# Row statistics of twelve of the sixteen tiles of each mixture of experts, taken in the stage in front of it

### What is the reference?

```python
x = x + attn_a(_layernorm(x), ...)   # 16 heads of 16, causal
x = x + ffn(_layernorm(x), ...)      # mixture of experts
x = x + attn_b(_layernorm(x), ...)   # state space layer with a feed-forward of width 1024
x = x + ffn(_layernorm(x), ...)      # the same mixture again

def _layernorm(x, axis=-1, eps=1e-05):
    m = jnp.mean(x, axis=axis, keepdims=True)
    v = jnp.var(x, axis=axis, keepdims=True)
    return (x - m) / jnp.sqrt(v + eps)

def _moe(x, Wg, W1, W3, W2, sw1, sw3, sw2):        # E = 8, H = 352, capacity C = 256
    probs = jax.nn.softmax(xt @ Wg, axis=-1)
    eidx = jnp.argmax(probs, axis=-1)
    ...                                             # each row to its expert, up to C rows
    h = silu(einsum(xd, W1)) * einsum(xd, W3)
    out = take(einsum(h, W2), ...) * gate
    shared = silu(xt @ sw1) * (xt @ sw3) @ sw2
    return out + shared
```

### Which lines change?

The statistics of tiles 0 to 11 are taken before each mixture begins, in buffers that both mixtures share; inside the mixture only the last four tiles are left, after `hidden(dve, 0, 0)`. `normalize(0)` to `normalize(2)` wait for no power any more, `normalize(1)` stands ahead of `turned(0)` and `normalize(2)` directly behind it, and the opening transposes go from 40 to 22.

```diff
+class NextNorm:
+    def row(self, dve, X, t):
+        dve.bn_stats(self.stats[:, t, :], X[:, t, :]).then_inc(self.done, 1)
+    def finish(self, dve):
+        n, s, done = self.n, self.stats, self.done
+        tot, dif, m2, q, m2e = (self.tmp[:, i, :] for i in range(5))
+        dve.wait_ge(done, n)
+        dve.tensor_tensor(tot, s[:, :, 1], s[:, :, 4], ALU.add).then_inc(done, 1)
...
+        dve.wait_ge(done, n + 6)
+        dve.tensor_tensor(self.ve[:, 0:n], q, m2e, ALU.add).then_inc(done, 1)
+    def power(self, pool, nhalf):
+        pool.wait_ge(self.done, self.n + 7)
+        pool.tensor_tensor(self.rstd[:, 0:self.n], self.ve[:, 0:self.n], nhalf, ALU.pow).then_inc(self.ready, 1)
...
 # attention, step s of batch b on VectorE
+                    if b == B - 1 and s in (10, 12, 13):
+                        if s == 10:
+                            misc.wait_emptied(dve, m_emptied, f"wo{b - 1}_1")
+                        for t in range(TB):
+                            after.row(dve, X, TB * (10, 12, 13).index(s) + t)
+                    if b == B - 1 and s == 14:
+                        after.finish(dve)
...
 # mixture, GpSimd
-                for part, (lo, hi) in enumerate(((0, TB), (TB, TILES))):
-                    pool.wait_ge(stat, LN_AT[part] + 7)
-                    pool.tensor_tensor(rstd[:, lo:hi], ve[:, lo:hi], nhalf[:, lo:hi], ALU.pow).then_inc(rstd_ready, 1)
+                pool.wait_ge(stat, TB + 7)
+                pool.tensor_tensor(rstd[:, LAST_ROW], ve[:, LAST_ROW], nhalf[:, LAST_ROW], ALU.pow).then_inc(rstd_ready, 1)
...
 # mixture, VectorE
                 def normalize(b):
-                    dve.wait_ge(rstd_ready, 1 if b == 0 else 2)
+                    if b == B - 1:
+                        dve.wait_ge(rstd_ready, 1)
...
-                statistics(0)
-                variances(0)
-                statistics(1)
                 normalize(0)
-                statistics(2)
+                normalize(1)
                 dve.wait_ge(wg_high, 1)
...
                 turned(0)
-                statistics(3)
-                variances(1)
+                normalize(2)
                 hidden(dve, 0, 0)
-                normalize(1)
+                last_statistics()
                 hidden(dve, 0, 1)
                 turned(1)
-                normalize(2)
                 hidden(dve, 0, 2)
...
 # mixture, TensorE
-                throwaway(40)
+                throwaway(22)
                 turn(0)
...
 # state space stage, VectorE, beside step p of the last batch's feed-forward
+                def next_norm(p):
+                    if p == 1:
+                        dve.wait_ge(added, AHEAD + 2 * (B - 1))
+                    if 1 <= p <= TILES - TB:
+                        after.row(dve, X, p - 1)
+                    if p == TILES - TB + 2:
+                        after.finish(dve)
```

More of the change, by code:

```diff
@@ L143, in run, with __init__, begin @@
         dve.tensor_tensor(self.ve[:, :], q, m2e, ALU.add).then_inc(done, 1)
+class NextNorm:
+    def __init__(self, m):
+        self.mean, self.ve, self.rstd = (m.sb(f"next_{n}", [P, TILES]) for n in ("mean", "ve", "rstd"))
+    def begin(self, m):
+        self.n = TILES - TB
+        self.stats, self.tmp = m.sb("next_stats", [P, self.n, 6]), m.sb("next_tmp", [P, 5, self.n])
+        self.done, self.ready = m.sem("next_done"), m.sem("next_ready")
+    def row(self, dve, X, t):
[5 more added lines that the diff above has]
+        dve.tensor_tensor(tot, s[:, :, 1], s[:, :, 4], ALU.add).then_inc(done, 1)
+        dve.tensor_tensor(dif, s[:, :, 1], s[:, :, 4], ALU.subtract).then_inc(done, 1)
+        dve.tensor_tensor(m2, s[:, :, 2], s[:, :, 5], ALU.add).then_inc(done, 1)
+        dve.wait_ge(done, n + 3)
+        dve.tensor_scalar(self.mean[:, 0:n], tot, 0.5, None, ALU.mult).then_inc(done, 1)
+        dve.scalar_tensor_tensor(q, dif, 0.25, dif, ALU.mult, ALU.mult).then_inc(done, 1)
+        dve.tensor_scalar(m2e, m2, 1.0 / D, EPS, ALU.mult, ALU.add).then_inc(done, 1)
+        dve.wait_ge(done, n + 6)
[3 more added lines that the diff above has]
+        pool.tensor_tensor(self.rstd[:, 0:self.n], self.ve[:, 0:self.n], nhalf, ALU.pow).then_inc(self.ready, 1)
 class Slots:
@@ L178, in attention_stage @@
 def attention_stage(nc, x_dram, wqkv, wo, rope, X, ident, banks, xd, ys, zero_rows, zeroed, const_loaded, const_loads,
-                    expert_weights, projections, norms_dram, split_experts, split_proj, staging, first_loaded):
+                    expert_weights, projections, norms_dram, split_experts, split_proj, staging, first_loaded, after):
     with ExitStack() as ctx:
@@ L193, in attention_stage @@
         rstd = sb("rstd", [P, TB])
-        nhalf = sb("nhalf", [P, TB])
+        nhalf = sb("nhalf", [P, TILES - TB])
+        after.begin(m)
         xn = sb("xn", [P, TB, D])
@@ L412, in power @@
                         pool.wait_ge(xn_ready, TB * r)
-                    pool.tensor_tensor(rstd[:, :], ln.ve[:, :], nhalf[:, :], ALU.pow).then_inc(rstd_ready, 1)
+                    pool.tensor_tensor(rstd[:, :], ln.ve[:, :], nhalf[:, 0:TB], ALU.pow).then_inc(rstd_ready, 1)
                 def rotation_sums(r, t):
@@ L482, in _ @@
                         split(j)
+                after.power(pool, nhalf[:, :])
             @block.scalar
@@ L1065, in experts_stage @@
 def experts_stage(nc, stage, split_experts, wg, X, ident, consts, token_ids, stack, xd, y, banks, zeroed, zeroings, NE,
-                  ahead=None, held=(), out=None, stored=None):
+                  after, ahead=None, held=(), out=None, stored=None):
     upper, ones, rank, first_slot = consts
@@ L1081, in experts_stage @@
         stats = sb("stats", [P, TILES, 6])
-        tot, dif, m2, mean, sq, m2e, ve, rstd, nhalf = (
-            sb(n, [P, TILES]) for n in ("tot", "dif", "m2", "mean", "sq", "m2e", "ve", "rstd", "nhalf"))
+        tot, dif, m2, sq, m2e, nhalf = (sb(n, [P, TILES]) for n in ("tot", "dif", "m2", "sq", "m2e", "nhalf"))
+        mean, ve, rstd = after.mean, after.ve, after.rstd
         xn = [sb(f"xn{b}", [P, TB, DW]) for b in range(B)]
@@ L1121, in experts_stage @@
         combined = sem("combined")
-        LN_AT = (TB, TILES + 7)
+        LAST_ROW = slice(TILES - TB, TILES)
         ROUTE_A, ROUTE_B = 8, 13
@@ L1380, in step, with last_statistics @@
                         dve.wait_ge(route, steps[0])
-                def statistics(b):
-                    for t in range(TB * b, TB * (b + 1)):
+                def last_statistics():
+                    at = LAST_ROW
+                    for t in range(TILES - TB, TILES):
                         dve.bn_stats(stats[:, t, :], X[:, t, :]).then_inc(stat, 1)
[L1386 to L1395, removed]
+                    v = stats[:, at, :]
+                    dve.wait_ge(stat, TB)
+                    dve.tensor_tensor(tot[:, at], v[:, :, 1], v[:, :, 4], ALU.add).then_inc(stat, 1)
+                    dve.tensor_tensor(dif[:, at], v[:, :, 1], v[:, :, 4], ALU.subtract).then_inc(stat, 1)
+                    dve.tensor_tensor(m2[:, at], v[:, :, 2], v[:, :, 5], ALU.add).then_inc(stat, 1)
+                    dve.wait_ge(stat, TB + 3)
+                    dve.tensor_scalar(mean[:, at], tot[:, at], 0.5, None, ALU.mult).then_inc(stat, 1)
+                    dve.scalar_tensor_tensor(sq[:, at], dif[:, at], 0.25, dif[:, at], ALU.mult,
@@ L1396, in variances @@
                                              ALU.mult).then_inc(stat, 1)
-                    dve.tensor_scalar(m2e[:, lo:hi], m2[:, lo:hi], 1.0 / D, EPS, ALU.mult, ALU.add).then_inc(stat, 1)
-                    dve.wait_ge(stat, done + 6)
-                    dve.tensor_tensor(ve[:, lo:hi], sq[:, lo:hi], m2e[:, lo:hi], ALU.add).then_inc(stat, 1)
+                    dve.tensor_scalar(m2e[:, at], m2[:, at], 1.0 / D, EPS, ALU.mult, ALU.add).then_inc(stat, 1)
+                    dve.wait_ge(stat, TB + 6)
@@ L1401, in normalize @@
+                    dve.tensor_tensor(ve[:, at], sq[:, at], m2e[:, at], ALU.add).then_inc(stat, 1)
                 def normalize(b):
                     dve.tensor_copy(xn[b][:, :, D:DW].bitcast(U32), token_ids[:, TB * b:TB * (b + 1)].unsqueeze(2))
-                    dve.wait_ge(rstd_ready, 1 if b == 0 else 2)
+                    if b == B - 1:
+                        dve.wait_ge(rstd_ready, 1)
                     for t in range(TB):
@@ L1768, in dve, with state_space_stage @@
         dve.tensor_scalar(self.neg_a[:, :], self.neg_a[:, :], -1.0, None, ALU.mult).then_inc(self.decay, 1)
-def state_space_stage(nc, X, ident, consts, banks, proj, y):
+def state_space_stage(nc, X, ident, consts, banks, proj, y, after):
     upper, ones = consts[0], consts[1]
@@ L1928, in ffn_pe, with rows @@
                     ins.then_inc(down_done, 1)
-        def rows(eng, body, step):
+        def rows(eng, body, step, beside=lambda p: None):
             body(0, lambda place: None, True, False)
@@ L1945, in rows @@
                 step(eng, B - 1, p)
```

(15 more changed lines are left out.)

### Where does the old version spend its time?

The page is one execution under the profiler, slowest core; times in us unless marked ns, Lnnn a source line. Parts: engine busy times, 40 slices in busy tenths (PEclk is TensorE's granted clock), DMA queues, the critical chain, the costliest instruction groups (busy, mean ns, idle before and its releaser), DMA issues. The chain is left out here.

```text
span 1004.2 us, 17568 instructions
## 1 busy us (share of the span) xinstructions
PE 864.8 (86%) x6580; PEld 702.9 (70%) x6580; DVE 627.8 (63%) x1540; ACT 444.6 (44%) x971; POOL 243.0 (24%) x319
## 2 busy tenths in 40 slices
PE   6678988988999789999675978978978798899995
PEld 5444444444544579999564968978978698799994
DVE  4778967866884455354598576675665544554455
ACT  2446766766777344243242442542442232443331
POOL 3014714832982023232110000100100000233220
PEclk9799999999999999999877899999999799999998
DMA  9700820850684261392260000000000002923815
GB/s 270 238 1 12 298 94 21 302 211 1 251 302 198 98 257 48 120 333 96 78 267 0 2 1 1 2 0 0 0 1 1 1 2 74 417 86 122 295 43 179
DMA packets 46493, 118.49 MB, mean 118 GB/s; under 512 B 5892, under 2 KB 28572, under 8 KB 42064
## 3 DMA queue, kind: packets, MB, share of 16 engines
q1 hardware_dynamic: 43344, 109.44, 30.3%
q0 software_dynamic: 3072, 8.03, 2.2%
HBM read 69.96 MB, written 47.87 MB: 117 GB/s over the span
## 5 line engine op out<-in xcount | busy, mean ns | idle before, releaser
L683 DVE TENSOR_REDUCE attn_nm<-banks 128x2 f32<-128x1024 f32 x128 | 154.1, 1218 | 34.1 <-PE banks L875 33.6
L539 ACT ACTIVATE attn_pt<-banks 128x512 f32<-128x512 f32 x256 | 139.6, 597 | 30.6 <-PE banks L897 27.6
L897 PE MATMUL banks<-attn_qp,attn_kp 64*128 64x512 f32 x256 | 103.4, 470 | 6.2 <-ACT attn_pt L539 5.4
L875 PE MATMUL banks<-attn_kp,attn_qp 64*128 64x512 f32 x256 | 89.6, 468 | 9.7 <-DVE attn_nm L683 6.8
L1192 ACT ACTIVATE moe_sil<-banks 128x256 f32<-128x256 f32 (+1 forms) x96 | 36.6, 382 | 135.7 <-PE banks L67 135.0
L65 PE MATMUL banks<-ssm_ft_hi,ssm_w_hi 128*128 128x256 f32 x256 | 77.2, 301 | 17.9 <-DVE ssm_work L1884 17.6
L912 PE MATMUL banks<-attn_pt,attn_v 128*32 128x256 f32 x1024 | 82.4, 397 | 6.8 <-ACT attn_ot L528 6.8
L1202 DVE TENSOR_TENSOR moe_hid<-moe_sil,banks 128x256 f32<-128x256 f32 (+1 forms) x96 | 40.1, 419 | 65.2 <-ACT moe_sil L1192 64.5
L1973 POOL TENSOR_TENSOR ssm_rq<-ssm_ms,proj_nhalf 128x4 f32<-128x4 f32 x8 | 11.7, 1460 | 268.7 <-DVE ssm_ms L2254 268.7
L897 PEld LDWEIGHTS banks<-attn_qp,attn_kp 64*128 64x128 f32 x256 | 42.7, 187 | 47.1 <-ACT attn_pt L539 25.2
L66 PE MATMUL banks<-ssm_ft_lo,ssm_w_hi 128*128 128x256 f32 x256 | 73.4, 287 | 0.0
(11 more groups left out here) (334 smaller groups left out, 2567.2 us busy)
## 6 DMA issues: line engine op xcount, KB each, us to landing
moe_expert_hi<-split_experts SPq DMA_DIRECT2D x14, 704.0 KB, 6.7
moe_expert_lo<-split_experts SPq DMA_DIRECT2D x14, 704.0 KB, 8.0
attn_raw<-in_wexp SPq DMA_DIRECT2D x18, 544.0 KB, 4.8
split_experts<-split_first_hi SPq DMA_DIRECT2D x5, 1088.0 KB, 6.5
split_experts<-split_first_lo SPq DMA_DIRECT2D x5, 1088.0 KB, 8.6
moe_expert_hi<-split_experts SPq DMA_DIRECT2D x14, 384.0 KB, 8.2
moe_expert_lo<-split_experts SPq DMA_DIRECT2D x14, 384.0 KB, 9.7
split_experts<-split_second_hi SPq DMA_DIRECT2D x4, 1088.0 KB, 6.6
```

Of the source, the lines that this page charges most:

```text
L539: act.activation(pt[:, T % 3, a, :], ps_sc[:, a % 2, :], ACT.Exp, scale=HD ** -0.5).then_inc(exp_done, 1)
L683: dve.tensor_reduce(nm[:, qt, 2 * i:2 * i + 2], ps_ring[:, ring.slot(name), :, :], AX_X, ALU.max, negate=True).then_inc(emptied["dve"], 1)
L875: ins = pe.matmul(o[:, half, :], qp[rows, i, at:at + P], kp[rows, i // 2, :], start=True, stop=True)
L897: pe.matmul(ps_sc[:, a % 2, :], kp[rows, g, P * kt:P * (kt + 1)], qp[rows, 2 * g + a // 2, :], start=True, stop=True).then_inc(sc_filled, 1)
```

### What were the times without the change?

| what | before |
|---|---|
| median of three runs | 1003.57 us (1003.29 to 1009.33) |
| time of the profiled execution / its span | 1006.05 / 1004.2 us |
| TensorE busy | 864.8 us, 86% of the span |
| VectorE busy | 627.8 us, 63% |
| ScalarE busy | 444.6 us, 44% |
| GpSimd busy | 243.0 us, 24% |
| mean granted TensorE clock | 0.944 of full speed |
| the two mixtures begin | 343.2 us and 845.8 us |

### What did the forecast say?

The first mixture's opening was taken as bound by its normalized rows, the second's by the shared weights' DMA. Terms -4.0, -0.5 and +0.3 us sum to -4.2 us: 999.4 us, range 996.0 to 1002.8.

### Faster or slower?

Change in run time: -0.51%.

| | before | after |
|---|---|---|
| median | 1003.57 us (1002.05 to 1009.33, five runs) | 997.81 us (995.60 to 999.15, five runs) |
| ratio | | 0.9949, 95% interval 0.9928 to 0.9970: 5.1 us faster (3.0 to 7.2) |
| span of the profiled execution | 1004.2 us | 997.2 us |
| PE / DVE / POOL busy | 864.8 / 627.8 / 243.0 us | 860.7 / 626.6 / 243.0 us |
| mean granted clock of it | 0.944 | 0.937 |

Timed again later, beside more runs of the kernel before, the changed kernel took 0.9938 of its time (0.9905 to 0.9970). The kernel is faster by 5 to 6 us, half a per cent. One of the 35 executions of the kernel before that stood beside the first four experiments took 1585.05 us and is left out of every comparison.

The account below looks back on a forecast made before the run.

Parts of the forecast that it names:

- first turn: First mixture's opening: TensorE's turn of batch 0, after the normalized rows, starts near 345.7 instead of 348.25, 2.5 us earlier.
- The second turn: First mixture's opening: the next turn on TensorE loses its 1.49 us wait for normalized rows, which are ready long before.
- Both were to be kept: First mixture: TensorE is nearly always busy behind the turns, so the 2.5 and 1.49 us gains last: -4.0 us.
- the -0.5: Second mixture's opening: shared weights' DMA still lands last, so 0, perhaps -0.5 us from VectorE having less to do between units.
- The added statistics: Stages in front of both mixtures: twelve statistics and small operations, 5 us of VectorE in each, allowed +0.3 us for both.
- The way to a slower kernel: Both openings: 22 transposes leave TensorE's clock low, 3.5 to 4 us each, evictions delayed: about 1006 us; over 1% slower 0.02.

Follow-up runs that it names:

- the first four experiments: Against the kernel before: first mixture's half alone 0.9950, second mixture's half alone 1.0010, changed kernel with 40 opening transposes 0.9980, statistics in front but unused 0.9999.

### Why was the prediction right?

The prediction was 999.4 us, 4.2 us less than before, with 996.0 to 1002.8 as its range. Measured were 997.8 us and a gain of 5.1 us (3.0 to 7.2), and 6.2 us (3.0 to 9.5) in a second session.

The main cause is the opening of the first mixture, where the statistics, GpSimd's power and the normalization had ended last in front of TensorE's first turn. With only that mixture's half of the change the kernel is 5.0 us faster (2.2 to 7.8), which within its interval is the whole gain; with only the second mixture's half it is 1.0 us slower (2.2 faster to 4.2 slower).

- The first turn was to come 2.5 us earlier, because the 22 throwaway transposes would then end last. Measured from the stage's first transpose it moved from 5.02 to 2.43 us, 2.6. Neither part does it alone. With 22 transposes and the statistics where they were, the turn stayed at 5.02 us and TensorE waited 2.43 us for the rows (kernel 0.9 us slower, 1.1 faster to 2.9 slower). With the statistics in front and 40 transposes, the turn came at 4.39 us, and 2.0 us of gain were left (5.1 faster to 1.1 slower).
- The second turn was to lose its wait of 1.49 us. It moved by 1.64 us more than the first, and its wait for the normalized rows is gone from the trace. No run prices this part by itself.
- Both were to be kept, because TensorE is busy behind them: -4.0 us. At the router's counting products, some 35 us into the mixture, the changed kernel was 4.2 us ahead (35.32 instead of 39.50 us after the stage's start, at a granted clock of 0.90 and 0.91), and over eight profiles the means with and without the earlier statistics are 4.2 us apart there. The half of the change in this mixture alone took 5.0 us off the time.
- In the second mixture the prediction gave 0, perhaps -0.5 us, since the shared weights land last, and its sum took the -0.5: with 0 it would have been -3.7 us and not -4.2. The turn there is 2.1 us nearer to the stage's start, and the wait for the weights grew from 4.21 to 5.60 us. The first product moved by 0.6 us, less than the 2 us by which that landing differs between executions. So the weights landing last is shown, and the -0.5 us is not: the change in this mixture alone measured 1.0 us slower (2.2 faster to 4.2 slower).
- The added statistics were to cost 0.3 us. With them taken in front and used by nobody the kernel changed by -0.1 us (-3.0 to +2.9); the end of attention became 0.08 us longer while VectorE took 20.4 us instead of 15.6 of its 40.
- The way to a slower kernel was that 22 transposes leave the clock low, at 3.5 to 4 us for each mixture. The row that it pointed to prices such a stretch lower: 40 transposes took 6.22 us instead of 4.56, 1.7 us more. The kernel before with nothing but its openings cut to 22 had a lower mean granted clock (0.936 against 0.942) and was 0.9 us slower (1.1 faster to 2.9 slower). So something of this way is there when the rows come late. In the changed kernel it did not show: its mean clock was 0.941 against 0.942, and with 40 transposes it was no faster.

The mechanism came out as forecast in the first mixture, which carries the gain. The sum was 0.9 us short of the first measurement and 2.0 us short of the second, inside both intervals. That it came so near to the median owes something to luck: terms as small as -0.5 and +0.3 us cannot be told from zero by runs whose intervals are 4 to 6 us wide, and the runs leave them open.

One reading had to be thrown away afterwards: the two profiled spans differ by 7.0 us, and 5.2 us appear in the state space stage, where the change does nearly nothing. In one stretch of it the same products had a granted clock of 0.83 before and 1.00 after. With unchanged code in that stage the changed kernel took 341.7 us for it in one profile, 344.4 in a second and 347.1 with its opening transposes put back to 40, against 346.9 of the kernel before.

### What carries over to other kernels?

Where a stage opens with a chain over three engines (statistics on one, a power on another, the normalization), whatever of its input is final before the barrier can be taken into slack of the stage in front: here 5 us of VectorE went where TensorE was the busy engine, and cost nothing measurable. Throwaway work in front of that chain has to be cut together with it: with the old 40 transposes the first turn came 2.0 us later and the mean span was 3.1 us longer (twice the standard error is 2.1 us) than with 22 in the first mixture, and cut alone they only turned into idle time. A second use of the same stage needs its own look at what lands last: in this one it was a DMA, and the same edit brought nothing that could be measured.

### What did the runs show of the hardware?

Spans of one and the same kernel follow TensorE's mean granted clock. Over the 18 executions of the kernel before in the second session the span lay between 993.8 us (clock 0.951) and 1006.2 us (0.932), with a correlation of -0.91 to the clock, and a least-squares line gives 5.6 us less span for 0.01 more clock; over 34 in the first session it was -0.82 and 6.0 us. Single profiles therefore differ by more than this change is worth, and only many timed runs showed it.

The two levels can be seen in the rows of the opening transposes. 40 of them took 4.56 us in one profile's second mixture (the statistics in front alone) and 6.22 us in the second mixture of the kernel before; 22 took 2.59 us in the changed kernel's first mixture and 4.20 us in that of its repeat. Within each pair the engine had done the same before: some 40 us in which it was nearly always busy (36.1 to 39.5 us of 40), and then 2.1 to 2.4 us idle at the barrier. The first rate, 0.11 us each, is that of the granted clock 1.00 (2.4 GHz); the longer times hold a part at 1.2 GHz (0.84 over the first 10 us of the repeat's first mixture).

The Trainium skill, page "TensorE: Matmul & The Clock Gate", section "What's actually happening", says that the number of matmuls that one and the same kernel runs at the lower clock at its start varies from run to run. The traces agree, and show it inside the kernel too: with the same program and the same waits the reduced clock lay in the first 10 us of the mixture (0.84) in one profile and in its third and fourth 10 us (0.79, 0.87) in the other.
